# The copies of the turned attention weights shared between VectorE and ScalarE, with every engine's order of work written anew

## The chip, the cores and the metric

The kernel runs on the 8 cores of one Trainium2 chip. Each core takes 2 of the 16 batch elements through the whole network, and nothing passes between cores. The metric is the device time of the slowest core in microseconds (us). TensorE (PE) multiplies matrices into PSUM, VectorE (DVE) and ScalarE (ACT) read PSUM, GpSimd (POOL) works on SBUF, and SyncE (SP) issues the DMAs.

## The reference

The input x is (16, 128, 128): batch, token, channel. Four blocks are added to it, each with a gate:

```
x = x + tanh(g_xattn[0]) * L0_xattn(layernorm(x), ctx)   # top-32 cross-attention, FiLM, long convolution, feed-forward
x = x + tanh(g_ffn[0])   * L0_ffn(layernorm(x))          # 8 experts, top 2
x = x + tanh(g_xattn[1]) * L1_xattn(layernorm(x), ctx)   # 16-head cross-attention to 77 context rows
x = x + tanh(g_ffn[1])   * L1_ffn(layernorm(x))          # a transformer of 6 layers

# L1_ffn, each of its 6 layers:
q, k, v = split(shift_tokens(x) @ Wqkv)                  # 16 heads of 64
q, k = l2norm(q) * qs, l2norm(k) * ks, both rotated with a length scale
x = softmax(q k^T * 8, inside a window of 32..64 tokens) v @ Wo + x
x = (a * gelu(gate)) @ W2 + b2 + x                       # a, gate from layernorm(shift_tokens(x)) @ W1 + b1
```

All matrices of the transformer are float32.

## The kernel before

Every engine has one in-order queue, written out by hand as a list of calls of small functions; each function waits on semaphores for what it needs and then issues its few instructions. There is no planner at run time: the order of these lists is the order of the work. An engine that waits holds everything behind it in its list.

**Before the transformer.** The first block builds the convolution's kernel from its parameters (`wave_turned`, `row_sines` on POOL; `row_cosines`, `rows_summed` on DVE; `kernel_rows`, `kernel_placed` on PE), while `x0_in`, `x0_top` and others do the top-32 attention. The experts follow (`expert_up`, `expert_down` on PE, `expert_gelu` on ACT, `expert_acc` on DVE, `route_top` on DVE for the routing), then the second cross-attention, for element 0 and then element 1: `x1_scores` (PE), `x1_softmax_in` (DVE), `x1_exp` (ACT), `x1_softmax` (DVE), `x1_probs` (POOL, half of the heads), `x1_probs_turned` (PE), `x1_probs_out` (ACT and DVE), `x1_outputs` (PE), `x1_out` (DVE). `layer_tables` on POOL makes the rotary tables, 2 of them for each layer (2 instructions each).

**The transformer.** It works on 12 units (`UNITS`), 6 layers of 2 elements; unit n is element n % 2 in layer n // 2, so unit n needs the result of unit n - 2. One loop turn of every engine carries pieces of up to four units, `new`, `mid`, `old` and `late`. In the order of the data a unit passes:

- `next_turned` or `down_turned` (PE): its input, turned, arrives in PSUM; `x_out_turned` (ACT, L1282) copies it.
- `rows_of(n, x, half)` (PE, L1036): queries (x = 0) and keys (x = 1) in two halves each; `squared` (ACT, L1290) takes their squares and `multiplied` (DVE, L1606) their products with the tables; `turned` (POOL, L639) adds the two products. The banks of PSUM are shared: the keys' rows wait until the queries' products are made.
- `squares_summed` (PE, L1052), `norms_inverted` (DVE, L1613 to L1622, eleven instructions in a chain): the norms; `values` (PE, L1043) and `values_out` (ACT, L1259); `key_norms_spread`, `query_norms_turned` (PE, L1061, L1068); `keys_normed` (DVE, L1640).
- `scores` (PE, L991, L997): 16 heads in four head groups g, two banks of pA (g = 0, 1) and two of pB (g = 2, 3).
- `maxima(n, g)` (DVE, L1669, L1673), `exps(n, g)` (ACT, L1297, four instructions), `sums_inverted(n, g)` (DVE, L1685), `probs(n, g)` (POOL, L644), `probs_turned(n, g)` (PE, L1074): softmax by head group; the weights are turned by PE into the group's own bank.
- `probs_turned_out(n, g)` (ACT, L1305): the turned weights of one group, 128x512, copied out of PSUM. `outputs(n, j)` (PE, L1088) needs groups 2j and 2j + 1.
- `attended_out` (ACT, L1311), `projected` (PE, L1095), `attended` (DVE, L1692), `shifted` (PE, L1101, L1102), `moments_out` (DVE), `root_of_variance` (POOL, L657), `normed` (DVE, L1646), `normed_turned` (PE, L1117), `normed_out` (DVE), `gate_up` and `linear_up` (PE, L972, L979), `gelus` (ACT, L1271), `gated` (DVE, L1663), `down` (PE, L1022) and `x_out` (DVE, L1679): the rest of the layer. `attended_kept` (POOL, L651) keeps a copy.

`identb` and `band` are the mask that `scores` puts into the banks first. `gelu_table` and `exp_table` (ACT) load the tables of functions ahead of their use.

## Time and profile before

| | us |
|---|---|
| median of 3 runs | 474.62 (473.65 to 475.89) |
| profiled execution, own time | 475.43 |
| span of its slowest core (core 2) | 473.5 |
| spans of the other cores | 467.9 to 471.4 |
| mean granted TensorE clock of core 2 | 0.96 |
| busy in the span: PE, DVE, ACT, POOL | 360.0, 294.6, 276.6, 182.1 |

### The profile page before, as it was taken

The numbers are of one execution on the slowest core, as the hardware profiler recorded it, in microseconds if no ns is written. First come the engines' busy times: TensorE is split into PE (matmuls) and PEld (weight loads), VectorE is DVE, ScalarE is ACT, GpSimd is POOL, SyncE is SP. The second block draws the span as 40 slices with busy tenths as digits, with TensorE's granted clock in tenths as the row PEclk, the third lists the DMA queues.
The fourth block names the chain that finished last, engine by engine and source line by source line (L and its number), as shares of the span: only waits on it lengthen the run. The fifth ranks groups of instructions, "written<-read, shape, count | busy, mean of one in ns | idle before, by whom it ended". The sixth has DMA issues, their size and how long they took to land.

```text
span 473.5 us, 10304 instructions; the slowest of 8 cores (467.9 to 473.5 us)
## 1 busy us (share of the span) xinstructions
PE 360.0 (76%) x3692; PEld 290.0 (61%) x3704; DVE 294.6 (62%) x792; ACT 276.6 (58%) x809; POOL 182.1 (38%) x191
## 2 busy tenths in 40 slices
PE   0161934698987869889897979797989898888584
PEld 0021823398874658667676767676767677676473
DVE  0879676535365766575757576767676667676502
ACT  4942100266563348494949595858585867767652
POOL 0128101314342725463636354454534252515220
PEclk9999999999898798999999999999999999999955
DMA  6995000000006000000600041003200230000000
GB/s 125 291 325 214 5 1 0 0 1 3 2 0 228 0 2 1 2 1 1 226 6 1 1 171 61 1 1 112 119 1 1 70 161 1 0 2 3 0 1 11
DMA packets 4165, 25.53 MB, mean 54 GB/s; under 512 B 939, under 2 KB 2196, under 8 KB 3092
## 3 DMA queue, kind: packets, MB, share of 16 engines
q1 hardware_dynamic: 4116, 24.88, 15.6%
q8 instruction: 30, 0.49, 0.4%
q14 instruction: 19, 0.16, 0.1%
HBM read 24.75 MB, written 0.13 MB: 53 GB/s over the span
## 4 chain that ended last, share of the span: by engine, by line
PE 42%; issue 22%; POOL 14%; DVE 12%; ACT 6%; DMA 2%; SPq 1%; POOLq 0%; DVEq 0%; ACTq 0%
PE pA L997 5%; ACT arena L1297 4%; PE pD L1095 4%; PE pC L1043 4%; POOL arena L644 4%; PE pD L1088 4%; DVE arena L1606 4%; POOL arena L639 3%; PE pD L972 2%; PE pC L1052 2%; PE pD L890 2%; PE pC L1061 2%; PE pD L979 2%; PE pB L900 2%; DVE mx L1669 2%
## 5 line engine op out<-in xcount | busy, mean ns | idle before, releaser
L644 POOL TENSOR_TENSOR arena<-arena,rsum 128x512 f32<-128x512 f32 x48 | 49.5, 1039 | 83.8 <-DVE rsum L1685 83.5
L639 POOL TENSOR_TENSOR arena<-arena 128x512 f32<-128x512 f32 x48 | 60.9, 1270 | 25.5 <-DVE arena L1606 25.5
L1036 PE MATMUL pC<-xsT,WL 128*128 128x128 f32 x384 | 52.9, 287 | 17.8 <-DVE arena L1606 13.0
L1036 PEld LDWEIGHTS pC<-xsT,WL 128*128 128x128 f32 x384 | 46.7, 195 | 24.4 <-issue 20.8
L1606 DVE TENSOR_TENSOR arena<-pC,tables 128x1024 f32<-128x1024 f32 x48 | 56.6, 1219 | 5.8 <-ACT arena L1290 5.8
L1297 ACT ACTIVATE arena<-pA,nm,rq 128x128 f32<-128x128 f32 x96 | 43.0, 474 | 2.4 <-DVE nm L1673 2.4
L1297 ACT ACTIVATE arena<-pB,nm,rq 128x128 f32<-128x128 f32 x96 | 43.4, 493 | 0.0
L1669 DVE TENSOR_REDUCE mx<-pA 128x4 f32<-128x512 f32 x24 | 16.5, 688 | 23.9 <-PE pB L997 23.9
L1259 ACT COPY arena<-pC 128x512 f32<-128x512 f32 x24 | 14.7, 611 | 23.8 <-PE pC L1043 23.8
L1271 ACT ACTIVATE gate<-pD,LC 128x128 f32<-128x128 f32 x36 | 10.6, 365 | 30.6 <-PE pD L972 30.6
L1290 ACT ACTIVATE arena<-pC 128x512 f32<-128x512 f32 x48 | 26.8, 620 | 2.7 <-PE pC L1036 2.7
L997 PEld LDWEIGHTS pA<-arena 32*128 32x128 f32 x384 | 22.4, 186 | 5.1 <-issue 5.1
L1095 PE MATMUL pD<-WL,arena 128*128 128x128 f32 x192 | 25.4, 287 | 0.0
L1088 PE MATMUL pD<-arena 128*64 128x128 f32 x384 | 25.3, 288 | 0.0
L1043 PE MATMUL pC<-WL,xsT 128*128 128x512 f32 x48 | 25.3, 608 | 0.0
L651 POOL TENSOR_TENSOR x_attended_b<-x_attended,B 128x128 f32<-128x128 f32 x12 | 5.5, 454 | 51.3 <-DVE x_attended L1692 51.3
L997 PE MATMUL pA<-arena 32*128 32x128 f32 x384 | 24.6, 276 | 0.0
L997 PE MATMUL pB<-arena 32*128 32x128 f32 x384 | 24.6, 276 | 0.0
L1095 PEld LDWEIGHTS pD<-WL,arena 128*128 128x128 f32 x192 | 23.1, 197 | 2.2 <-ACT arena L1311 1.9
L1452 ACT ACTIVATE arena<-pD,CO 128x128 f32<-128x128 f32 x64 | 18.1, 368 | 10.7 <-PE pD L890 6.2
L1074 PE MATMUL pB<-ident_sb,arena 128*128 128x128 f32 x96 | 17.1, 304 | 9.3 <-POOL arena L644 9.3
L1088 PEld LDWEIGHTS pD<-arena 128*64 128x64 f32 x384 | 22.3, 144 | 2.2 <-issue 2.2
(323 smaller groups left out, 931.9 us busy)
## 6 DMA issues: line engine op xcount, KB each, us to landing
WL<-w_l SPq DMA_DIRECT2D x6, 2624.0 KB, 11.4
arena<-mw SPq DMA_DIRECT2D x1, 2048.0 KB, 17.9
WL<-mw SPq DMA_DIRECT2D x1, 2048.0 KB, 23.7
W<-w SPq DMA_DIRECT2D x1, 972.0 KB
R<-r SPq DMA_DIRECT2D x1, 840.0 KB, 11.8
W<-w SPq DMA_DIRECT2D x1, 568.0 KB, 13.3
rope_sb<-rope SPq DMA_DIRECT2D x1, 384.0 KB
B<-l_b SPq DMA_DIRECT2D x1, 384.0 KB
```

The costliest lines, as they stand in the source:

```text
L639: pool.tensor_tensor(r[:, 4 * x + 1 + half, :], r[:, 4 * x + 1 + half, :], r[:, 4 * x + 3 * (1 - half), :], ALU.add).then_inc(done[f"{name ...
L644: pool.tensor_tensor(prob[:, 4 * g:4 * g + 4, :], prob[:, 4 * g:4 * g + 4, :], rsum[:, in_group(g)].unsqueeze(2).to_broadcast([T, 4, T]), ...
L997: ins = pe.matmul(group(g)[:, 128 * c:128 * c + 128], r[at, 1 + half, c, :], r[at, 5 + half, c, :], start=False, stop=(c == 3 and half == ...
L1036: ins = pe.matmul(bank[name][:, 128 * c:128 * c + 128], weight(n, W_QKV + x * INNER + 512 * half + 128 * c, 128), xsT[:], start=True, stop ...
L1043: pe.matmul(bank[f"v{j}"], xsT[:], weight(n, W_QKV + 2 * INNER + 512 * j, 512), start=True, stop=True).then_inc(done[f"v{j}"], 1)
L1088: ins = pe.matmul(bank[f"O{j}"][o:o + E, at:at + T], v[:, n % 2, E * h:E * h + E], probT[:, h, :], start=True, stop=True)
L1095: ins = pe.matmul(bank["y"], oT[:, c, :], weight(n, W_O + D * c, D), start=(c == 0), stop=(c == 7))
L1290: act.activation(sq[:, 2 * x + half, :], bank[name[0] + name[1]], ACT.Square).then_inc(done[name[0] + "sq" + name[1]], 1)
L1297: ins = act.activation(prob[:, h, :], group(g)[:, 128 * (h % 4):128 * (h % 4) + 128], ACT.Exp, bias=nm[:, h:h + 1], scale=rq[:, n % 2, h:h ...
L1452: ins = act.activation(gT[e % 2][:, c, :], pD[:, e % 2, 128 * c:128 * c + 128], ACT.Gelu, bias=co("mb1", 4 * e + c))
L1606: dve.tensor_tensor(out_, src, tab, ALU.mult).then_inc(done[f"{name}m{b}"], 1)
L1669: dve.tensor_reduce(mx[:, in_group(g)], chunks(group(g)), AX.X, ALU.max).then_inc(dve_own.sem, dve_own.step("done"))
```

## The change

A function `probs_turned_out(n, g)` of the same form is added to VectorE; the loops call it there for groups 1 and 3, and on ScalarE for groups 0 and 2. Beside that, the order of calls is written anew on POOL, PE, ACT and DVE, from the first block to the last loop turn. No instruction is added or left out. On PE and ACT the loop is cut at another place, so that pieces which stood at the end of one turn stand at the start of the next.

```diff
 # VectorE
+            def probs_turned_out(n, g):
+                dve.wait_ge(done[f"PT{g}"], n + 1)
+                dve.wait_ge(done[f"O{g // 2}"], n)
+                dve.tensor_copy(probT[:, 4 * g:4 * g + 4, :], chunks(group(g))).then_inc(done[f"p{g}"], 1)
...
             row_factors()
+            row_cosines()
             x0_in(1)
-            row_cosines()
...
             route_centre(1)
-            route_top(1)
             expert_acc(0, 5)
             expert_acc(0, 6)
-            route_weights(1)
+            route_top(1)
             expert_acc(0, 7)
             x1_in(0)
+            x1_centre(0)
+            route_weights(1)
             route_acc(1)
-            x1_centre(0)
...
+            x1_softmax_in(1)
+            x1_softmax(1)
             x1_next_centre(0)
-            x1_softmax_in(1)
+            x1_probs_out(1)
             multiplied(0, 0, 1)
             multiplied(0, 0, 0)
-            x1_softmax(1)
+            multiplied(0, 1, 1)
             multiplied(0, 1, 0)
-            multiplied(0, 1, 1)
-            x1_probs_out(1)
             norms_inverted(0)
...
                 if mid < UNITS:
+                    maxima(mid, 3)
+                    maxima(mid, 0)
+                    maxima(mid, 2)
+                    sums_inverted(mid, 3)
+                if new < UNITS:
+                    multiplied(new, 0, 1)
+                if mid < UNITS:
                     maxima(mid, 1)
-                    maxima(mid, 2)
-                    maxima(mid, 0)
+                    sums_inverted(mid, 0)
+                if new < UNITS:
+                    multiplied(new, 0, 0)
+                if old < UNITS:
+                    x_out(old)
+                if mid < UNITS:
                     sums_inverted(mid, 1)
                 if new < UNITS:
-                    multiplied(new, 0, 0)
-                    multiplied(new, 0, 1)
+                    multiplied(new, 1, 1)
                 if mid < UNITS:
+                    probs_turned_out(mid, 3)
                     sums_inverted(mid, 2)
-                    maxima(mid, 3)
-                    sums_inverted(mid, 0)
-                if old < UNITS:
-                    x_out(old)
+                    probs_turned_out(mid, 1)
                 if new < UNITS:
                     multiplied(new, 1, 0)
-                    multiplied(new, 1, 1)
-                if mid < UNITS:
-                    sums_inverted(mid, 3)
-                if new < UNITS:
                     norms_inverted(new)
 # POOL
             context_spread(1)
-            layer_tables(0, 0)
             x1_probs(0)
-            layer_tables(0, 1)
-            layer_tables(1, 0)
             x1_root(1)
             x1_out_root(0)
+            layer_tables(0, 0)
+            layer_tables(0, 1)
+            x1_probs(1)
+            turned(0, 0, 1)
+            layer_tables(1, 0)
             turned(0, 0, 0)
-            turned(0, 0, 1)
-            x1_probs(1)
+            turned(0, 1, 1)
+            turned(0, 1, 0)
+            x1_out_root(1)
             layer_tables(1, 1)
-            turned(0, 1, 0)
-            turned(0, 1, 1)
+            probs(0, 3)
             later_tables(0)
-            x1_out_root(1)
+            turned(1, 0, 0)
+            later_tables(1)
             probs(0, 1)
+            probs(0, 0)
             probs(0, 2)
...
                 if mid < UNITS:
-                    probs(mid, 1)
-                if new < UNITS:
-                    turned(new, 0, 1)
-                if mid < UNITS:
-                    probs(mid, 2)
+                    probs(mid, 3)
                     probs(mid, 0)
                 if new < UNITS:
                     turned(new, 0, 0)
                 if mid < UNITS:
-                    probs(mid, 3)
+                    probs(mid, 1)
+                    probs(mid, 2)
+                if new < UNITS:
+                    turned(new, 0, 1)
+                if mid < UNITS:
+                    attended_kept(mid)
                 if new < UNITS:
                     turned(new, 1, 1)
                 if mid < UNITS:
-                    attended_kept(mid)
                     root_of_variance(mid)
                 if new < UNITS:
                     turned(new, 1, 0)
 # PE
             x1_scores(1)
+            x1_probs_turned(1, 0)
+            x1_probs_turned(1, 1)
             next_turned(0)
+            x1_outputs(1)
             rows_of(0, 0, 1)
...
-            x1_probs_turned(1, 1)
-            x1_probs_turned(1, 0)
             squares_summed(0)
-            x1_outputs(1)
-            values(0, 0)
             x1_projected(1)
...
+                if 0 <= late < UNITS:
+                    probs_turned(late, 2)
+                    outputs(late, 0)
+                    outputs(late, 1)
+                    projected(late, 0)
+                    projected(late, 1)
+                if old < UNITS:
+                    values(old, 0)
                 if 0 <= late < UNITS:
                     shifted(late)
...
                 if mid < UNITS:
+                    rows_of(mid, 0, 1)
                     rows_of(mid, 0, 0)
-                    rows_of(mid, 0, 1)
+                if old < UNITS:
+                    probs_turned(old, 3)
                 if 0 <= late < UNITS:
                     down(late)
                 if mid < UNITS:
+                    rows_of(mid, 1, 1)
                     rows_of(mid, 1, 0)
-                    rows_of(mid, 1, 1)
                 if old < UNITS:
                     probs_turned(old, 1)
-                    probs_turned(old, 2)
                     probs_turned(old, 0)
                 if mid < UNITS:
-                    values(mid, 0)
                     squares_summed(mid)
-                if old < UNITS:
-                    probs_turned(old, 3)
-                    outputs(old, 0)
-                    outputs(old, 1)
-                    projected(old, 0)
-                    projected(old, 1)
 # ACT
             x1_turned_out(1)
             x1_queries_out(1)
-            x_out_turned(0)
-            squared(0, 0, 1)
-            squared(0, 0, 0)
             x1_exp(1)
-            squared(0, 1, 1)
-            squared(0, 1, 0)
             x1_probs_out(1)
-            values_out(0, 0)
             x1_attended_out(1)
-            values_out(0, 1)
 
             for h in range(2, UNITS + 3):
                 new, mid, old, late = h, h - 1, h - 2, h - 3
-                if mid < UNITS:
-                    x_out_turned(mid)
+                if 0 <= late < UNITS:
+                    exp_table(late)
                 if old < UNITS:
-                    exps(old, 1)
-                if mid < UNITS:
-                    squared(mid, 0, 0)
-                    squared(mid, 0, 1)
+                    x_out_turned(old)
+                if 0 <= late < UNITS:
+                    exps(late, 3)
                 if old < UNITS:
-                    exps(old, 2)
-                    exps(old, 0)
-                if mid < UNITS:
-                    squared(mid, 1, 0)
-                    squared(mid, 1, 1)
+                    squared(old, 0, 1)
+                    squared(old, 0, 0)
+                if 0 <= late < UNITS:
+                    exps(late, 0)
+                    exps(late, 1)
                 if old < UNITS:
-                    exps(old, 3)
-                    probs_turned_out(old, 0)
-                    probs_turned_out(old, 1)
-                if mid < UNITS:
-                    values_out(mid, 0)
+                    squared(old, 1, 1)
+                if 0 <= late < UNITS:
+                    exps(late, 2)
                 if old < UNITS:
-                    probs_turned_out(old, 2)
-                    probs_turned_out(old, 3)
-                    attended_out(old, 0)
-                    attended_out(old, 1)
-                    gelu_table(old)
-                if mid < UNITS:
-                    values_out(mid, 1)
+                    squared(old, 1, 0)
+                if 0 <= late < UNITS:
+                    probs_turned_out(late, 0)
+                    probs_turned_out(late, 2)
+                    attended_out(late, 0)
+                    attended_out(late, 1)
+                    gelu_table(late)
                 if old < UNITS:
-                    gelus(old)
-                    exp_table(old)
+                    values_out(old, 0)
+                    values_out(old, 1)
+                if 0 <= late < UNITS:
+                    gelus(late)
```

In the experts, PE now issues `expert_down(0, e)` one place earlier against `expert_up`, and `x1_turned(0)`, `x1_queries(0)` and `x1_scores(0)` before `expert_down(1, 1)`.

## Rows read from the trace of the kernel before

**Rows 1.** Chain of waits, whole run: start, duration (us), engine, tile, line.
```profile
173.51 0.70 DVE mx L1669
...
297.01 0.70 DVE mx L1669
...
321.53 0.70 DVE mx L1669
```

**Rows 2.** One stretch: PE, PEld, DVE, ACT, POOL busy us (instructions), clock, DMA, GB/s.
```profile
297.00:321.50 24.50, 21.55 (x249) 17.32 (x252) 16.70 (x39) 17.43 (x52) 11.87 (x12) 1.00 0.01 1
```

**Rows 3.** Timeline of PE, one loop turn: start, us, instruction, [idle before, releaser].
```profile
289.11 0.43 PE L1101 MATMUL pD<-x_attended,shift_sb 128*128 128x64 f32 x2 [0.38 <-DVE x_attended L1692]
...
306.24 0.66 PE L1074 MATMUL pA<-ident_sb,arena 128*128 128x128 f32 x4 [0.34 <-POOL arena L644]
306.73 1.02 PE L1043 MATMUL pC<-WL,xsT 128*128 128x512 f32 x2
```

**Rows 4.** Timeline of DVE before the loop: start, us, instruction.
```profile
161.07 1.21 DVE L2063 COPY arena<-pD 77x1024 f32<-77x1024 f32 x1
```

**Rows 5.** Timeline of ACT, the same loop turn.
```profile
299.72 1.11 ACT L1290 ACTIVATE arena<-pC 128x512 f32<-128x512 f32 x2
...
304.21 1.12 ACT L1290 ACTIVATE arena<-pC 128x512 f32<-128x512 f32 x2
...
306.93 1.13 ACT L1305 COPY arena<-pA 128x512 f32<-128x512 f32 x2
```

**Rows 6.** Timeline of DVE, this loop turn and the end of the one before.
```profile
284.65 0.63 DVE L1615 TENSOR_SCALAR rnT<-ss 128x128 int32<-128x128 int32 x1
...
300.42 2.36 DVE L1606 TENSOR_TENSOR arena<-pC,tables 128x1024 f32<-128x1024 f32 x2 [0.37 <-ACT arena L1290]
...
303.47 0.74 DVE L1673 SCALAR_TENSOR_TENSOR nm<-mx,rq 128x4 f32<-128x4 f32 x1
```

**Rows 7.** Timeline of POOL, the same loop turn.
```profile
300.14 1.04 POOL L644 TENSOR_TENSOR arena<-arena,rsum 128x512 f32<-128x512 f32 x1 [5.95 <-DVE rsum L1685]
302.92 1.27 POOL L639 TENSOR_TENSOR arena<-arena 128x512 f32<-128x512 f32 x1 [1.74 <-DVE arena L1606]
```

**Rows 8.** Timelines of PE and POOL around the loop's start.
```profile
178.25 2.89 PE L1036 MATMUL pC<-xsT,WL 128*128 128x128 f32 x16 [2.02 <-DVE arena L1606]
...
190.72 1.82 POOL L618 TENSOR_SCALAR tables<-rope_sb,LC 128x256 f32<-128x256 f32 x2
```

**Rows 9.** Timelines of POOL, DVE and PE in the first block.
```profile
32.37 1.46 POOL L169 TENSOR_TENSOR N<-N,minus_half 128x1 f32<-128x1 f32 x1 [17.31 <-DVE N L162]
...
33.46 1.23 DVE L1711 TENSOR_TENSOR arena<-arena,tables 128x1024 f32<-128x1024 f32 x1
...
46.71 7.00 PE L798 MATMUL pC<-arena 128*16 128x8 f32 x256 [6.68 <-DVE arena L1711]
```

**Rows 10.** Timeline of PE in the experts.
```profile
116.51 1.13 PE L900 MATMUL pB<-WL,arena 128*128 128x128 f32 x8 [1.16 <-DVE XD L2022]
```

**Rows 11.** Timelines of DVE, ACT, POOL and PE, second cross-attention of element 1.
```profile
150.21 0.56 DVE L2040 TENSOR_REDUCE arena<-pB 128x5 f32<-128x385 f32 x1 [2.13 <-PE pD L937]
...
152.29 1.09 DVE L2045 TENSOR_TENSOR tables<-pD,arena 128x385 f32<-128x385 f32 x2
...
154.97 1.23 ACT L1478 ACTIVATE tables<-tables 128x1232 f32<-128x1232 f32 x1
...
156.23 1.44 DVE L2052 TENSOR_REDUCE arena<-tables 128x16 f32<-128x1232 f32 x1 [0.58 <-ACT tables L1478]
...
158.17 1.79 POOL L628 TENSOR_TENSOR tables<-tables,arena 128x616 f32<-128x616 f32 x1
...
158.94 1.99 PE L948 MATMUL pD<-ident_sb,tables 128*77 128x128 f32 x8 [1.24 <-DVE tables L2057]
...
163.74 1.08 PE L958 MATMUL pB<-arena 77*32 77x128 f32 x32
163.79 0.29 DVE L1613 TENSOR_SCALAR ss<-pC 128x128 f32<-128x128 f32 x1 [1.51 <-PE pC L1052]
```

More of the change, by code:

```diff
@@ L2144, in _ @@
             f0_out(1)
+            expert_acc(0, 4)
             route_in(1)
-            expert_acc(0, 4)
             route_centre(1)
-            route_top(1)
             expert_acc(0, 5)
             expert_acc(0, 6)
-            route_weights(1)
+            route_top(1)
             expert_acc(0, 7)
             x1_in(0)
+            x1_centre(0)
+            route_weights(1)
             route_acc(1)
-            x1_centre(0)
             expert_acc(1, 0)
             expert_acc(1, 1)
+            x1_softmax_in(0)
             expert_acc(1, 2)
-            x1_softmax_in(0)
             expert_acc(1, 3)
             expert_acc(1, 4)
+            x1_softmax(0)
             expert_acc(1, 5)
-            x1_softmax(0)
             expert_acc(1, 6)
@@ L2184, in _ @@
             query_norms_out(0)
+            maxima(0, 3)
             maxima(0, 1)
@@ L2187, in _ @@
             maxima(0, 0)
-            maxima(0, 3)
+            sums_inverted(0, 3)
+            multiplied(1, 0, 1)
             multiplied(1, 0, 0)
+            probs_turned_out(0, 3)
+            sums_inverted(0, 0)
             sums_inverted(0, 1)
-            multiplied(1, 0, 1)
+            multiplied(1, 1, 1)
             sums_inverted(0, 2)
-            sums_inverted(0, 0)
+            probs_turned_out(0, 1)
             multiplied(1, 1, 0)
-            multiplied(1, 1, 1)
-            sums_inverted(0, 3)
             norms_inverted(1)
```

72 lines of the change are left out of this document (34 added, 38 removed).

## The prediction

> **What bounds the kernel now.** I read the spans of the cores first (in the table above), then the chain of waits, then the timelines of the four engines through one loop turn and through the stretch before the loop. The chain shows the same event, the first `maxima` after `scores`, at 297.01 and at 321.53 [rows 1]: a loop turn lasts 24.5 us. The same event of unit 0 stands at 173.51, so about 173 us lie before the loop's rhythm and eleven turns follow. Within a turn PE is busy 21.6 of 24.5 us, ACT 17.4, DVE 16.7, POOL 11.9 [rows 2]: PE sets the pace, and its order is what counts. I call the end of `scores` S (296.98) and the end of `projected` Y.
>
> From Y to S, PE waits only once, 0.38 us for DVE's `attended` before `shifted` [rows 3]; Y is thus 288.73 and the way from Y to S 8.25 us. From S to the next Y (313.25) are 16.27 us. There, PE waits for the softmax: ACT's exponentials, DVE's reciprocals and POOL's multiplications. The last such wait ends at 306.24, when POOL has released group 0 [rows 3], and from there to Y PE works without a break: two `probs_turned`, `values` 0, `squares_summed`, `outputs`, `projected`.
>
> **The loop after the change.** The two copies on DVE first. The trace has no 128x512 copy on DVE; the nearest row is the 77x1024 copy out of PSUM, 1.21 us [rows 4], so about 0.65 each, and between 0.6 and 1.2. In the new list they lie behind `multiplied(1, 1)` and `sums_inverted` 2. The norms of the next unit can begin at S + 12, about as now (S + 11.9), and what needs them comes at Y + 2.4, some 2.9 us after their end. The first of them finds its group turned long before (PE does it by S + 4.9); the second waits for `probs_turned` of group 1 at S + 10.1, with the last product of the keys and the norms queued behind it on DVE, and `outputs` 0 waiting for it on PE, which is busy elsewhere until S + 12.15. I cost the copies at 0; without that cover it is 1.3 us a turn.
>
> Now S to Y with the new lists. A group of exponentials takes 1.75 us on ACT (299.72 to 304.21 holds two groups and two `squared` of 0.5 each), a pair of `squared` about 1.0 [rows 5]; `multiplied` 1.2 [rows 6]; `probs` 1.04 and `turned` 1.27 [rows 7]. Group 3 goes first: exponentials from S + 1.0 to 2.75, `squared` of the queries to 3.75, group 0 to 5.5, group 1 to 7.25. DVE makes the products of query half B by 4.65 and, after the sum of group 0, half A by 6.95. POOL: `probs` 3 ends at 4.2 (PE has waited 1.2 for it, with `down` and the keys' rows queued behind, and `x_out` waiting for `down`, which DVE asks for only at 6.9), `probs` 0 at 6.95, `turned(0, 0)` at 8.3, `probs` 1 at 9.35. Then PE turns groups 1 and 0 until 10.6, sums squares until 11.6, turns group 2 (released at 11.05) until 12.15, and with 3.9 for `outputs` and `projected` Y lies at S + 16.05: 0.2 less than now. From Y to S, `values` 0, of some 0.9 us [rows 3], now stands ahead of `shifted`. It fills the wait of 0.38 and costs the other 0.5; `moments_out`, `root_of_variance` and `normed` move with it but stay ahead of PE, and `turned(1, 1)` fits on POOL before the root. The turn becomes 24.5 - 0.2 + 0.5 = 24.8. Bounds: PE cannot do better than the release of group 2 plus what follows it, 24.35; with every step on POOL 0.3 later, 25.1. Ten turns: +3.0, from -1.5 to +6.
>
> **The first turn.** The POOL list puts two `later_tables` of 1.82 us each [rows 8] between `probs(0, 3)` and `probs(0, 1)`. Group 1 is then released at S + 10.6 rather than 9.35 and groups 0 and 2 one and two multiplications later; Y slips by 1.7 against the other turns. Now the first turn has 0.9 more than the others, and loses this. With the longer way from Y, +1.1 (0 to 2.5).
>
> **The first block.** `x0_in(1)` moves behind `row_cosines`, two DVE multiplications of some 1.2 us [rows 9]: its root on POOL, which starts at 32.37 now, starts 2.5 us later. That root took 1.46 us, as it ran against these multiplications and had to wait for the first; it saves some 0.9 by coming after them. `wave_turned`, `row_sines`, `rows_summed` and `kernel_rows` follow in one chain with nothing to spare (PE waited 6.68 us for it), and DVE later stands idle for `kernel_rows`, so +1.6 (0.9 to 2.5).
>
> **The experts.** PE's waits there are short (1.16 us for `expert_acc` at 116.51 [rows 10]). `route_top` moved back, and the second cross-attention of element 0 interleaved earlier, remove that one and the half clock behind it, but the softmax then holds up `expert_acc(1, 2)`. Stepping through the lists with the present durations I get the end of `x1_scores(1)` at 148.0 instead of 150.2: -2.2 (-4 to 0). `x1_root(1)` now waits for POOL's tables for only 0.3 us, so nothing more comes from the tables' move.
>
> **The second cross-attention of element 1.** This is the largest term. Now, PE fills the time of that softmax with unit 0's rows, and DVE puts their products between the two halves of the softmax; `norms_inverted(0)` starts at 163.79 [rows 11], 13.6 us after `x1_scores(1)`. In the new lists, PE issues `x1_probs_turned(1, ...)` and ACT `x1_attended_out(1)` ahead of `x_out_turned(0)`, so unit 0 cannot begin until element 1's attention is done. Serially, with the durations of these rows [rows 4, 11]: `x1_softmax_in` 3.1 (six instructions, 150.21 to 153.4), exponential 1.23, sum and reciprocal 1.7, POOL 1.79, two turns on PE at the lower clock, 1.8 from start to start, DVE's copy 1.21, `x1_outputs` 1.08, two copies on ACT 0.6, handovers 0.4: 14.7. From `x_out_turned(0)`, first rows 0.95, square 0.6, two `multiplied` 2.4, rows and square of the second key half, in part hidden, 0.7, two more `multiplied` or, for PE, the squares' sum, 2.4: 7.0. So 21.7 where there were 13.6: +8.1 (7 to 10, the upper end with the rows at half clock too).
>
> **Norms against POOL.** Then `norms_inverted(0)` meets POOL. The trace shows such meetings: the second instruction of the norms took 0.63 us at 284.65, and a tiny DVE instruction 0.74 at 303.47, which ended just as POOL's `turned` of 302.92 did, at 304.2 [rows 6, 7]. DVE waited until POOL had finished. In the new list POOL has a table, `turned(0, 0, 0)`, `turned(0, 1, 1)` and `turned(0, 1, 0)` in a row just there. If each of the eleven dependent steps can lose the turn to POOL, three POOL instructions of 1.27 come in between: +3.6; if only the first is held, +0.4. The tiny instruction at 303.47 reads two operands from SBUF like nine of the eleven, so I take +3.6 (0.4 to 3.8). The Trainium skill ("SBUF — State Buffer", "SBUF: two separate sides") calls the pair of ports of DVE and POOL an exclusive lock held for a whole instruction, and counts a DVE instruction with two SBUF inputs among those that need it; by that rule the sum is the one with 3.6, by the held first instruction alone it would be 3.2 less. Behind the norms, unit 0's way to S(0) loses an idle stretch, 9.7 us from 163.79 to 173.5, 3.5 of it the norms; now 5.3 behind them: -0.9.
>
> **The end** has the same instructions in another order of groups; PE turns two groups back to back before the last: +0.3 (-0.3 to 1).
>
> Sum: 1.6 - 2.2 + 8.1 + 3.6 - 0.9 + 1.1 + 3.0 + 0.3 = +14.6. The profiled execution's own 475.43 gives 490.0; it lies 0.8 above the median, so for the median 474.62 + 14.6 = 489.2.
>
> **The rivals.**
> - *The norms go through and the turn keeps its length*: only the serial attention costs. 489.2 - 3.2 - 3.0 = 483.0. For it: only the first step of the norms is seen held now. Chance 0.10.
> - *The clock falls in the loop.* The granted clock is 1.00 now throughout the turn [rows 2]; in the loop's first turn, after PE had waited 2.02 us, it fell to 0.50, and sixteen `rows_of` multiplications took 2.89 us instead of about 2.0 [rows 8], with the `probs_turned` behind them some 1.7 us in all. The new turn has waits of 1.2, 0.55 and 1.4 us after S where there are 0.4, 0.9 and 0.75. If each of ten turns lost 1.7: 506. Against it: the waits are shorter than 2 us each. Chance 0.08.
> - *ACT paces the loop, and the kernel gets faster.* Two copies of some 0.62 us (one and its drain; a pair takes 1.13) [rows 5] leave ACT's queue; if the chain exponentials, copies, `outputs` set the turn, it falls by 1.24, to 23.3, in eleven turns -13.6. Against the other terms (+10.5 without the first turn's) that gives 471.5. It decides from a turn of 23.5. Against it: ACT is idle 7 of 24.5 us, and PE's last wait ends on POOL, not on a copy. Chance 0.05.
> - Something between, a turn shorter by 0.9: about the same as before, 0.05.
>
> **The numbers.** The forecast, 489.2, has 0.72. Its own range, with the bounds of the terms taken together (the loop's ±4 and the others' ±3.5 in quadrature): 483 to 495. For 8 in 10 I take 480 to 496, which leaves out the falling clock, the faster loop and what lies between (0.18). Half a percent is about what a measurement can tell from no change. Faster by over 0.5% 0.05, within 0.05, slower 0.90.
>
> **What would show it.** From `x1_scores(1)` to the first norms, a gap on PE of some 8 us, and unit 0's rows not before 160; then the steps of the first norms with POOL's `turned` between them; S(0) near 184 rather than 173.5; turns of 24.8 with the first near 26.5; in the turn `values` 0 ahead of `shifted` and no wait there, and a wait of PE before the turn of group 3. I am wrong if PE turns out to be held elsewhere between S and Y (a turn under 24.3 or over 25.1), if the norms run in 3.5 us, or if S(0) comes before 178.

## The result, and the profile after

The changed kernel is slower: a median of 496.5 us in 4 runs against 475.3 of the kernel before on the same chip. The ratio is 1.042 (95% interval 1.035 to 1.050); one of the runs, 520.5, was in the slower state, in which the cores of a die run longer at a lower clock, and counts in the median but not in the ratio. On the 474.6 of the prediction, 1.042 is 494.6. The forecast was 489.2, from 480 to 496: the direction and the place of the largest loss were right, the size was some 5.4 us short.

The profiled execution took 496.34, its slowest core (core 7) a span of 494.5. I set that beside core 2 of the kernel before, span 473.5, and go by the prediction's steps, in us; the whole duration of a step stands in brackets. On core 7 everything in the first block starts 1.35 later (ACT's first cosine); that is not the change.

| step | predicted | measured |
|---|---|---|
| first block, up to `kernel_rows` | +1.6 | +0.9 |
| experts, up to the start of `x1_scores(1)` | -2.2 | -2.1 |
| `x1_scores(1)` itself | 0 | +0.9 |
| end of `x1_scores(1)` to the first norms | +8.1 (21.7) | +9.8 (23.4) |
| first norms | +3.6 (7.1) | +2.6 (6.1) |
| norms to S(0) | -0.9 (5.3) | +3.0 (9.2) |
| first loop turn | +1.1 | +1.5 |
| ten turns | +3.0 | +4.5 |
| behind S(11) | +0.3 | -1.3 |

The measured rows and the 1.35 add up to 21.15, for the 21.0 between the two spans. Three rows are partly differences between the two cores and not the change. The last one is taken up further below. `x1_scores(1)` itself takes 2.3 to 4.5 on the cores of either kernel (median 3.9 before, 3.7 after). And the experts' -2.1 holds against cores 2 and 6 of the kernel before only: there the clock fell behind the wait of 1.16 us at 116.51, and on the other six cores it did not. Core 2, then core 0 of the kernel before (window, then busy time and instructions of PE, PE's weight loads, DVE, ACT and POOL, then the granted clock, DMA share and GB/s):

```profile
116.00:122.00 6.00, 4.96 (x28) 4.75 (x29) 3.15 (x16) 3.43 (x8) 1.63 (x3) 0.72 0.00 0
116.00:122.00 6.00, 5.46 (x46) 5.04 (x46) 3.49 (x16) 3.92 (x12) 1.04 (x2) 1.00 0.00 0
```

Counted from ACT's first cosine, `x1_scores(1)` starts at 122.5 on cores 2 and 6 of before, at 120.0 to 120.5 on its other cores, and at 120.4 to 121.7 (median 121.3) on the cores of the changed kernel. Against six of eight cores, then, `x1_scores(1)` starts some 0.9 later, which is what the first block loses, and the experts' new orders gain nothing.

The three rows that matter most hold on every core. From the scores' end to the norms the changed kernel takes 22.5 to 24.7 (before mostly 13.4 to 13.8), for the norms 6.0 to 6.1, and from the norms to S(0) 8.1 to 9.3 (before 5.8 to 6.2).

The stretches of the changed kernel, core 7, in the same columns:

```profile
151.00:166.00 15.00, 5.19 (x54) 4.37 (x54) 8.00 (x11) 2.67 (x4) 2.36 (x2) 0.61 0.00 0
166.00:175.00 9.00, 7.26 (x67) 6.57 (x68) 5.25 (x6) 2.39 (x4) 3.53 (x4) 0.83 0.00 0
175.00:181.00 6.00, 1.97 (x5) 0.67 (x5) 5.66 (x12) 1.28 (x3) 3.25 (x3) 0.86 0.00 0
181.00:190.00 9.00, 7.75 (x81) 5.76 (x81) 2.73 (x8) 0.00 (x0) 2.38 (x3) 0.52 0.01 2
...
241.00:267.00 26.00, 22.73 (x256) 18.49 (x248) 17.13 (x41) 16.65 (x50) 11.90 (x12) 0.93 0.30 105
...
291.00:316.00 25.00, 21.73 (x276) 17.93 (x268) 17.05 (x41) 16.66 (x50) 11.89 (x12) 1.00 0.33 109
```

The clock is at 0.52 in the 9 us ahead of S(0): the lower level nearly throughout. PE's timeline of the same stretch says what came before it (start, duration, in brackets the wait and what ended it):

```profile
148.18 3.03 PE L937 MATMUL pD<-tables,arena 128*128 128x385 f32 x4
159.40 1.99 PE L948 MATMUL pA<-ident_sb,tables 128*77 128x128 f32 x8 [8.19 <-POOL tables L628]
161.18 1.59 PE L948 MATMUL pD<-ident_sb,tables 128*77 128x128 f32 x8
...
165.85 3.59 PE L1036 MATMUL pC<-xsT,WL 128*128 128x128 f32 x16 [0.63 <-ACT xsT L1283]
...
180.74 2.07 PE L1061 MATMUL pC<-rnT,key_heads_sb 128*128 128x128 f32 x8 [4.03 <-DVE rnT L1615]
182.60 0.42 PE L1068 MATMUL pC<-ident_sb,rnT 128*128 128x128 f32 x1
184.28 1.01 PE L991 MATMUL pA<-band_sb,identb_sb 128*128 128x512 bf16 x2 [1.25 <-issue]
```

PE waits 8.19 us for the softmax, as foretold, and 4.03 us for the norms. What stands behind a wait is slow: the sixteen multiplications of `rows_of` take 3.59 (2.05 in a loop turn at clock 1.00), the key norms 2.07 (1.05). The scores run from 184.28 to 189.7, 5.5 us where the loop needs 2.9. This I had not counted.

DVE's and POOL's timelines at the first norms:

```profile
174.58 0.29 DVE L1606 TENSOR_SCALAR ss<-pC 128x128 f32<-128x128 f32 x1
174.91 0.94 DVE L1608 TENSOR_SCALAR rnT<-ss 128x128 int32<-128x128 int32 x1
175.88 1.25 DVE L1611 TENSOR_TENSOR rh<-rnT 128x128 f32<-128x128 f32 x1
177.17 1.23 DVE L1613 SCALAR_TENSOR_TENSOR rh<-rh,ss 128x128 f32<-128x128 f32 x1
178.44 0.29 DVE L1615 SCALAR_TENSOR_TENSOR rnT<-rh,rnT 128x128 f32<-128x128 f32 x1
...
189.88 0.69 DVE L1662 TENSOR_REDUCE mx<-pB 128x4 f32<-128x512 f32 x1 [3.94 <-PE pB L997]
```

```profile
172.71 1.82 POOL L618 TENSOR_SCALAR tables<-rope_sb,LC 128x256 f32<-128x256 f32 x2
174.50 3.75 POOL L639 TENSOR_TENSOR arena<-arena 128x512 f32<-128x512 f32 x3
```

POOL's three `turned` fill 174.50 to 178.25. The step that reads PSUM (174.58) goes through in 0.29; the next three are held, each until one `turned` ends, and lose 0.71 + 0.96 + 0.94 = 2.6. From 178.44 on a step takes 0.29 again.

A loop turn of PE, with DVE's copies in it:

```profile
292.92 2.05 PE L1036 MATMUL pC<-xsT,WL 128*128 128x128 f32 x16 [0.37 <-ACT xsT L1283]
296.02 0.66 PE L1074 MATMUL pB<-ident_sb,arena 128*128 128x128 f32 x4 [1.06 <-POOL arena L644]
...
298.88 1.13 PE L1036 MATMUL pC<-xsT,WL 128*128 128x128 f32 x8 [0.64 <-DVE arena L1599]
301.14 1.09 PE L1074 MATMUL pA<-ident_sb,arena 128*128 128x128 f32 x8 [1.13 <-POOL arena L644]
302.16 1.08 PE L1052 MATMUL pC<-arena,heads_sum_sb 128*32 128x128 f32 x32
```

```profile
300.86 0.68 DVE L1678 COPY arena<-pB 128x512 f32<-128x512 f32 x1
...
301.83 0.69 DVE L1678 COPY arena<-pA 128x512 f32<-128x512 f32 x1 [0.21 <-PE pA L1074]
```

This turn is 24.4 us, 0.1 less than before. But three of core 7's ten turns last 26.0 to 26.3, such as that from 241.26:

```profile
250.59 1.56 PE L1074 MATMUL pA<-ident_sb,arena 128*128 128x128 f32 x8 [1.13 <-POOL arena L644]
252.08 1.94 PE L1052 MATMUL pC<-arena,heads_sum_sb 128*32 128x128 f32 x32
```

From the start of the turns of group 1 to the end of the squares' sum it is 3.43 instead of 2.10, behind the same wait. Each core has one to three such turns in ten, at various places, 20 of 80 in all; in the kernel before, no core has one.

### The profile page after: what moved, and what is told of

It reads as the page before. It is cut to its first block, busy times and chain, and to the rows that moved or that the text cites. A ratio compares the mean times of both kernels' runs of the same rounds, so it can differ in the third digit from the quotient of the medians.

```text
span 494.5 us, 10314 instructions; the slowest of 8 cores (488.8 to 494.5 us)
## 1 busy us (share of the span) xinstructions
PE 362.4 (73%) x3704; PEld 293.1 (59%) x3704; DVE 307.0 (62%) x816; ACT 266.3 (54%) x784; POOL 179.9 (36%) x191
## 4 chain that ended last, share of the span: by engine, by line
PE 47%; issue 18%; POOL 12%; ACT 12%; DVE 9%; DMA 1%; POOLq 0%; SPq 0%; ACTq 0%; DVEq 0%
ACT arena L1298 7%; PE pD L1095 4%; PE pD L1088 4%; PE pA L997 4%; PE pC L1043 4%; POOL arena L639 3%; POOL arena L644 3%; PE pA L1074 3%; PE pC L1052 3%; DVE arena L1599 3%; PE pD L890 2%; PE pD L972 2%; PE pB L900 2%; PE pC L1061 2%; PE pD L979 2%
## 5 line engine op out<-in xcount | busy, mean ns | idle before, releaser
L1599 DVE TENSOR_TENSOR arena<-pC,tables 128x1024 f32<-128x1024 f32 x48 | 58.6, 1222 | 13.4 <-ACT arena L1291 13.4
L1036 PEld LDWEIGHTS pC<-xsT,WL 128*128 128x128 f32 x384 | 47.1, 197 | 17.4 <-issue 13.8
L1662 DVE TENSOR_REDUCE mx<-pB 128x4 f32<-128x512 f32 x24 | 16.5, 687 | 26.6 <-PE pB L997 26.6
L1291 ACT ACTIVATE arena<-pC 128x512 f32<-128x512 f32 x48 | 28.5, 616 | 5.2 <-PE pC L1036 5.2
L1074 PE MATMUL pA<-ident_sb,arena 128*128 128x128 f32 x96 | 17.0, 333 | 16.2 <-POOL arena L644 16.2
L997 PEld LDWEIGHTS pA<-arena 32*128 32x128 f32 x384 | 24.0, 198 | 5.5 <-issue 5.5
L997 PE MATMUL pA<-arena 32*128 32x128 f32 x384 | 26.3, 289 | 0.0
L997 PE MATMUL pB<-arena 32*128 32x128 f32 x384 | 26.3, 289 | 0.0
L1074 PEld LDWEIGHTS pA<-ident_sb,arena 128*128 128x128 f32 x96 | 13.1, 168 | 18.9 <-POOL arena L644 18.9
L997 PEld LDWEIGHTS pB<-arena 32*128 32x128 f32 x384 | 24.0, 198 | 0.0
```

Source lines behind the costliest of these rows:

```text
L997: ins = pe.matmul(group(g)[:, 128 * c:128 * c + 128], r[at, 1 + half, c, :], r[at, 5 + half, c, :], start=False, stop=(c == 3 and half == ...
L1036: ins = pe.matmul(bank[name][:, 128 * c:128 * c + 128], weight(n, W_QKV + x * INNER + 512 * half + 128 * c, 128), xsT[:], start=True, stop ...
L1074: ins = pe.transpose(group(g)[:, 128 * i:128 * i + 128], prob[:, 4 * g + i, :], ident[:])
L1291: act.activation(sq[:, 2 * x + half, :], bank[name[0] + name[1]], ACT.Square).then_inc(done[name[0] + "sq" + name[1]], 1)
L1599: dve.tensor_tensor(out_, src, tab, ALU.mult).then_inc(done[f"{name}m{b}"], 1)
L1662: dve.tensor_reduce(mx[:, in_group(g)], chunks(group(g)), AX.X, ALU.max).then_inc(dve_own.sem, dve_own.step("done"))
```

## The experiments

The first `maxima` of each unit splits every run into the same four parts. All values are medians over the eight cores (us). The cores start up to 2 us apart, for reasons that are not the change's, so S(0) is counted from ACT's first cosine of the first block, which comes at 23.9 to 26.1. Medians of S(0) scatter by about 1 us all the same: e6 differs from the changed kernel in nothing ahead of S(0). "Long" counts turns over 25.5 among the 80 of all cores (ten on each).

| run | ratio to before (95%) | S(0) from the cosine | first turn | ten turns | long |
|---|---|---|---|---|---|
| before | 1 | 147.3 | 25.3 | 245.1 | 0 |
| changed | 1.042 (1.035 to 1.050) | 162.0 | 27.0 | 249.5 | 20 |
| e1_order_back | 1.008 (1.005 to 1.012) | 148.1 | 27.3 | 248.7 | 18 |
| e12_serial_in_before | 1.029 (1.022 to 1.035) | 161.3 | 25.1 | 245.1 | 0 |
| e2_copies_alone | 0.999 (0.997 to 1.001) | 147.2 | 25.3 | 246.2 | 0 |
| e10_copies_on_act | 0.992 (0.989 to 0.996) | 147.7 | 24.2 | 242.9 | 0 |
| e3_pe_filled | 1.043 (1.041 to 1.045) | 162.2 | 27.8 | 247.9 | 15 |
| e5_pe_filled_whole | 1.034 (1.030 to 1.037) | 156.9 | 27.2 | 249.5 | 21 |
| e6_loop_filled | 1.031 (1.027 to 1.035) | 162.9 | 28.4 | 244.8 | 0 |
| e4_table_earlier | 1.039 (1.037 to 1.041) | 161.3 | 27.8 | 248.0 | 15 |
| e7_first_turn | 1.005 (1.003 to 1.008) | 148.0 | 24.4 | 249.5 | 24 |
| e8_turn_0_earlier | 0.991 (0.987 to 0.994) | 147.7 | 24.2 | 243.4 | 0 |
| e9_first_block_back | 0.989 (0.985 to 0.993) | 147.4 | 24.2 | 243.3 | 0 |
| e11_stretch_filled | 0.989 (0.986 to 0.993) | 146.7 | 24.2 | 243.4 | 0 |

### Is it the order around the second cross-attention?

e1_order_back, shown on PE (ACT, DVE and POOL alike):

```diff
             x1_scores(1)
-            x1_probs_turned(1, 0)
-            x1_probs_turned(1, 1)
             next_turned(0)
-            x1_outputs(1)
             rows_of(0, 0, 1)
...
             rows_of(0, 1, 0)
+            x1_probs_turned(1, 1)
+            x1_probs_turned(1, 0)
             squares_summed(0)
+            x1_outputs(1)
             x1_projected(1)
```

> The changed kernel with only the order around the second cross-attention of element 1 put back as it was before (unit 0's rows, squares and products ahead of that attention on all engines, POOL's list up to the loop too); first block, experts and loop stay as changed. Against 496.5 of the changed kernel: if the loss sits in this stretch (from the scores to the first norms 13.6 instead of 23.4 us, the norms 3.5 instead of 6.1, behind them 6.2 instead of 9.2), S(0) comes 15.4 us earlier and the time is 481. If the serial attention alone is due to this order, and the slow norms and the low clock stay, 487. If the loss sits in the loop's new order or in the first block, nothing moves: 496.

Measured: 479.6 us, S(0) 13.9 earlier, the norms from 163.40 to 167.0 on core 6. e12_serial_in_before makes the opposite edit, on the kernel before:

> The kernel before with nothing but the changed order around the second cross-attention of element 1 on all four engines (its attention first, then unit 0's rows); first block, experts, copies and loop as before. If that order alone makes the main loss, whatever the loop does, S(0) comes 14 to 16 us later and the time is 489 to 491. If it needs the other edits (the experts' new order ahead of it, or the changed loop behind it), less: 475 to 483.

Measured: 488.5 us, S(0) 14.0 later, 22.5 us from the scores' end to the norms on core 7. The order is both needed and enough for about 14 us, whatever stands around it. Some 4 us stay in e1 (ratio 1.008), above all in the first turn and the loop.

### Do the copies cost or give anything?

e2_copies_alone, DVE's loop (two lines leave ACT's):

```diff
                     sums_inverted(mid, 3)
+                    probs_turned_out(mid, 1)
+                    probs_turned_out(mid, 3)
                 if new < UNITS:
                     norms_inverted(new)
```

> The kernel before with nothing but the two copies of groups 1 and 3 moved to DVE, behind the last reciprocal and ahead of the next unit's norms; all other orders as before. My theory: ACT's copies are not what PE waits for, so nothing is gained; copy 3 has to wait for PE's turn of group 3 (end 309.28), so the norms begin near 310.1 instead of 308.83, end near 313.8, and attended, behind them on DVE, starts some 0.5 us after Y instead of at once: a turn of 24.8 to 25.1 instead of 24.5, 479 to 482 instead of 475.2. Rival, ACT paces the loop: turn 23.3, 462. Rival, the copies are free in any place: 475.

Measured: 476.1 beside 475.8, turn 24.62 instead of 24.51. DVE's and PE's timelines, core 4:

```profile
311.50 0.69 DVE L1683 COPY arena<-pB 128x512 f32<-128x512 f32 x1 [1.44 <-PE pB L1074]
312.11 0.28 DVE L1611 TENSOR_SCALAR ss<-pC 128x128 f32<-128x128 f32 x1
...
315.50 0.28 DVE L1696 TENSOR_TENSOR x_attended<-pD,XD 128x128 f32<-128x128 f32 x1
```

```profile
315.84 0.43 PE L1101 MATMUL pD<-x_attended,shift_sb 128*128 128x64 f32 x2 [0.47 <-DVE x_attended L1696]
```

The mechanism is the expected one, its price lower: in this place the copies push the norms straight up to `attended`, and PE's wait ahead of `shifted` becomes 0.47 instead of 0.38 [rows 3]. (The norms lost nothing to POOL this time, which gave 0.4 back.) That ACT has two copies less gains nothing: a turn is 0.1 longer. e10_copies_on_act asks the same of the new order, on the best version so far (below):

```diff
 # ACT
+                    probs_turned_out(late, 3)
                     probs_turned_out(late, 0)
+                    probs_turned_out(late, 1)
                     probs_turned_out(late, 2)
```

> The kernel with the second cross-attention, the first turn and group 0's turn put right (0.9905 of the kernel before), with the two copies of groups 1 and 3 back on ACT, in the order 3, 0, 1, 2 behind its last square, and none on DVE. If the copies are off the path on either engine, as the prediction costed them, the turn stays within 0.1 of 24.3 and the time within 1 us of 470. If moving them to DVE is what lets PE go on early (outputs would wait for ACT's queue of four copies of 0.6), the turn grows by 0.5 to 1.2 and the time to 475 to 483.

Measured: 0.992 beside 0.991, ten turns 0.5 shorter. On core 2, ACT copies three groups by 306.9, in the time in which PE sums squares and turns group 2. Moving the two copies, which the change is named after, is thus worth at most 0.1 us a turn in either of the two orders tested. The 21 us are lost by the orders of work: e8 below keeps the copies on DVE and is faster than the kernel before.

### Is the slow PE behind its waits slow because it waited?

e3_pe_filled adds transposes of a constant that nobody reads:

```diff
             x1_scores(1)
+            busy(pA[:, 0, 128:256], 24)
             x1_probs_turned(1, 0)
...
                     values(old, 1)
+                    if old == 0:
+                        busy(pA[:, 1, 0:128], 16)
                     key_norms_spread(old)
```

> The changed kernel with transposes that nobody reads put into two waits of PE: 24 behind the second cross-attention's scores (where PE waits 8.19 us) and 16 ahead of the first key norms (where it waits 4.03 us). If the stretch behind the norms is long because the granted clock has fallen to half after these waits, the scores of unit 0 take 2.9 instead of 5.6 us, the key norms 1.05 instead of 2.07, the first sixteen rows 2.0 instead of 3.59: S(0) 4 to 6 us earlier, 490.5 to 492.5 instead of 496.5. If those matmuls are slow for another reason: 496.5, or more if the added transposes run longer than the waits.

Measured: 495.3 us, outside the 490.5 to 492.5 of the expectation, and S(0) within the scatter of the changed kernel's (162.2 and 162.0). The added transposes took 2.78 and 1.91 us, so the waits kept 5.57 and 2.31, and the rows still took 3.75. The key norms became fast (1.16 here, and on six of eight cores), the scores in part. With so few of them the run decides nothing. e5_pe_filled_whole has 68, 32 and, ahead of the scores, 10:

> As the kernel with 24 and 16 added transposes, but with as many as the waits hold at the duration measured there (24 took 2.78 us, 16 took 1.91): 68 in the wait of 8.19 us behind the second cross-attention's scores, 32 in the wait of 4.03 us ahead of the key norms, and 10 ahead of unit 0's scores. In the first such run the wait had 5.57 and 2.31 us left, the turns and rows behind the first still ran at half the granted clock (1.99 and 3.75 us), the key norms took 1.16 instead of 2.07 and the scores 4.6 instead of 5.6. If PE's own idleness is what makes the rest slow: first turn 1.0 to 1.2, sixteen rows 2.0, scores 2.9 us, S(0) 4 to 6 us earlier than in the changed kernel, 490.5 to 492.5. If only part of the stretch depends on it, as the first such run says so far, 494 to 496. If the added transposes run past the waits, 497 to 500.

Measured: 490.5 us, as expected, and S(0) 5.1 earlier, on every core. PE's timeline, core 4:

```profile
151.12 7.59 PE L1122 MATMUL pA<-ident_sb 128*128 128x128 f32 x68
159.48 1.10 PE L948 MATMUL pA<-ident_sb,tables 128*77 128x128 f32 x8 [0.77 <-POOL tables L628]
...
164.53 2.02 PE L1036 MATMUL pC<-xsT,WL 128*128 128x128 f32 x16 [0.63 <-ACT xsT L1293]
...
178.12 1.16 PE L1061 MATMUL pC<-rnT,key_heads_sb 128*128 128x128 f32 x8 [0.53 <-DVE rnT L1625]
...
180.75 0.59 PE L991 MATMUL pA<-band_sb,identb_sb 128*128 128x512 bf16 x2 [0.27 <-issue]
```

```profile
151.00:166.00 15.00, 12.61 (x134) 11.63 (x133) 8.00 (x11) 2.98 (x5) 3.30 (x3) 1.00 0.10 40
```

With PE busy the granted clock stays at 1.00 on this core; on the others it is 0.89 to 1.00 in this stretch, where the changed kernel had 0.61, and 1.00 on all of them from there up to S(0). From the scores' end to the norms 20.7 us pass (20.7 to 22.0 over the cores), behind the norms 5.8 on every core: near my 21.7 and 5.3, which had the upper level for most of it. The Trainium skill ("TensorE: Matmul & The Clock Gate", "What's actually happening") says that activity releases the throttle and idleness brings it back; this run beside the changed kernel shows it, as nothing but unread work was added.

e6_loop_filled puts 8 such transposes ahead of the turns of groups 3 and 1 in each of the ten turns:

> The changed kernel with eight transposes that nobody reads (0.93 us by the duration measured for 24) in each loop turn's two longest waits of PE: ahead of the turn of group 3 (1.06 us) and ahead of the turn of group 1 (1.13 us). In the changed kernel one to four of ten turns are 1.6 us longer than the others, with the granted clock fallen behind one of these waits, and no turn of the kernel before is, where the longest wait is 0.93. If these waits make the clock fall, all ten turns come to 24.4 and the time to 492 to 494. If the clock falls for another reason, the long turns stay: 496.5. If the added work ends later than the waits did, each turn is longer by the excess.

Measured: 489.7 us, more gained than the expected 492 to 494. None of the 80 turns is long, ten turns take 244.8 instead of 249.5. The long turns thus come from PE's two waits; which of the two it is, or whether it takes both, is not shown, as both were filled together. (Each core had one to three of ten long in the changed kernel, not up to four, as the expectation says. The first turn, which has no added work, was 1.4 longer: its granted clock was 0.88 instead of 0.94. Core 4 of the changed kernel has such a first turn too, of 28.4.)

### Are the first norms held by POOL's `turned`?

e4_table_earlier:

```diff
             layer_tables(0, 1)
+            layer_tables(1, 0)
             x1_probs(1)
             turned(0, 0, 1)
-            layer_tables(1, 0)
             turned(0, 0, 0)
```

> The changed kernel with one table of POOL (two instructions, 1.82 us) moved from between two turned to ahead of the second softmax's multiplication, where POOL is idle for 5.98 us. If the first norms are long because POOL's turned run between their steps, the turned now follow their products at once, at most one of 1.25 us is left between the norms' steps, and the norms take 4.0 to 4.8 instead of 6.1: 494.5 to 495.5 instead of 496.5, more if the clock falls less behind them. If the norms are long for another reason, 496.5. If the table in its new place holds up the softmax's subtractions on DVE, up to 1.8 later.

Measured: 493.9 us, S(0) 0.7 earlier. The time alone does not tell this run from the changed kernel (1.037 to 1.041 lies within 1.035 to 1.050), but the rows do. On core 6 two `turned` instead of three lie beside the norms, and two steps are held instead of three:

```profile
176.96 1.14 DVE L1608 TENSOR_SCALAR rnT<-ss 128x128 int32<-128x128 int32 x1
178.13 1.25 DVE L1611 TENSOR_TENSOR rh<-rnT 128x128 f32<-128x128 f32 x1
179.42 0.29 DVE L1613 SCALAR_TENSOR_TENSOR rh<-rh,ss 128x128 f32<-128x128 f32 x1
```

```profile
176.74 2.49 POOL L639 TENSOR_TENSOR arena<-arena 128x512 f32<-128x512 f32 x2 [0.72 <-DVE arena L1599]
```

The norms take 5.3 us on every core (5.25 to 5.36), where the changed kernel took 6.00 to 6.13, as one hold is gone and the two that are left cost 0.91 and 0.96. I had expected 4.0 to 4.8 with at most one `turned` left, and missed that. That the held steps end one by one with POOL's instructions holds here too.

### The first turn, and a version that beats both

e7_first_turn is e1 with POOL's and DVE's first turn in the order of the other turns. POOL's list up to the loop's second turn, in part:

```diff
             turned(0, 1, 1)
+            later_tables(0)
             x1_out_root(1)
             probs(0, 3)
-            later_tables(0)
+            probs(0, 0)
             turned(1, 0, 0)
-            later_tables(1)
             probs(0, 1)
-            probs(0, 0)
             probs(0, 2)
```

> The kernel with the order around the second cross-attention put back (479.6), and in the loop's first turn POOL's two later tables taken out from between probs 3 and the other probs (one ahead of the turn, one behind it), POOL and DVE in the order of the other turns. If these tables are what makes the first turn 27.3 us where it was 25.3 before, it falls to 24.9 to 25.4 and the time to 477.5. If the first turn is long because of the granted clock alone, or of its other orders, it stays at 27: 479.6.

Measured: 477.3 us, first turn 24.4 instead of 27.3. The order of POOL and DVE was the first turn's whole loss. What the tables do in it stands in e1's own trace, core 6, POOL and then PE:

```profile
177.24 1.83 POOL L618 TENSOR_SCALAR tables<-rope_sb,LC 128x256 f32<-128x256 f32 x2
...
180.28 1.83 POOL L618 TENSOR_SCALAR tables<-rope_sb,LC 128x256 f32<-128x256 f32 x2
182.07 3.04 POOL L644 TENSOR_TENSOR arena<-arena,rsum 128x512 f32<-128x512 f32 x3
```

```profile
183.16 2.11 PE L1074 MATMUL pA<-ident_sb,arena 128*128 128x128 f32 x8 [3.40 <-POOL arena L644]
185.21 1.84 PE L1052 MATMUL pC<-arena,heads_sum_sb 128*32 128x128 f32 x32
```

POOL's multiplications stand behind both tables. PE waits 3.40 us for the first of them (1.13 in e7), and what follows the wait runs at the lower level: the granted clock of this turn is 0.94, and 1.00 in e7. The share of DVE's order is not shown apart. e8_turn_0_earlier, on top of e7:

```diff
                     rows_of(mid, 1, 1)
+                if old < UNITS:
+                    probs_turned(old, 0)
+                if mid < UNITS:
                     rows_of(mid, 1, 0)
                 if old < UNITS:
                     probs_turned(old, 1)
-                    probs_turned(old, 0)
```

> The kernel before this one (order of the second cross-attention and first turn put back), and in the loop PE turns group 0 ahead of the rows of the second key half, in the 0.64 us for which it waited for DVE there. If PE's order sets the pace, the turn of group 1 and the squares' sum come 0.3 us earlier and a turn is 24.1 instead of 24.4: 3 us less, 474.5, and less still where the shorter waits keep the granted clock up (1.6 us for each turn that keeps it). If ACT's last square or POOL's multiplication sets it, the turn stays 24.4 and the time that of the kernel before this one.

Measured: 470.0 us beside 474.9 of the kernel before on the same chip: a ratio of 0.991 (0.987 to 0.994), about 1% below the kernel before and well below the changed one. PE's loop turn, core 5:

```profile
298.20 0.66 PE L1074 MATMUL pB<-ident_sb,arena 128*128 128x128 f32 x4 [1.00 <-POOL arena L644]
...
300.98 0.66 PE L1074 MATMUL pA<-ident_sb,arena 128*128 128x128 f32 x4 [0.57 <-POOL arena L644]
301.48 1.06 PE L1036 MATMUL pC<-xsT,WL 128*128 128x128 f32 x8
303.37 0.66 PE L1074 MATMUL pA<-ident_sb,arena 128*128 128x128 f32 x4 [0.84 <-POOL arena L644]
304.26 1.08 PE L1052 MATMUL pC<-arena,heads_sum_sb 128*32 128x128 f32 x32 [0.23 <-ACT arena L1293]
```

The turn itself gains only 0.1 and not the 0.3 expected, since ACT's last square now ends the wait (0.23); but the wait of 1.13 is split, and no turn is long any more: ten turns 243.4 instead of 249.5. e9_first_block_back undoes the first block's edit as well:

```diff
+            x0_in(1)
             row_cosines()
-            x0_in(1)
```

> The kernel with the second cross-attention, the first turn and group 0's turn put right (0.9905 of the kernel before, 470.0 beside 474.9), and DVE's first root of the second element ahead of the row cosines again, as before the change. Compared from the end of ACT's cosine and sine in the two traces, PE's kernel rows start 0.9 us later in the changed kernel (23.4 after 22.6). If that is what the move costs, S(0) comes 0.9 earlier and the time is 469.1. If the move costs what my prediction said, 468.4. If nothing waits for it, 470.0.

Measured: 469.7 us, and `kernel_rows` 22.3 us behind ACT's sine on the cores compared, instead of 23.2: the 0.9 that the change cost there. S(0) comes only 0.3 earlier, which lies within the scatter, and the time does not tell the two apart. e11_stretch_filled, the same with 13, 16 and 12 unread transposes ahead of the loop:

> The kernel with also the first block's order put back, and transposes that nobody reads in three waits of PE ahead of the loop: 13 ahead of the rows of the second key half (wait of 1.64), 16 ahead of the second cross-attention's turns (1.4 to 2.0), 12 ahead of unit 0's scores (1.4). If the clock follows PE's own work here too, the turns take 1.1 each instead of 1.99 and 1.91 and the rows 2.0 instead of 2.9, which lies partly on the way to the first norms: 0.5 to 1.5 us less than without them. If the way to the norms is DVE's alone, the same time.

Measured: 469.9, no gain in time. On every core the turns take 1.10 instead of 1.99, and the first norms come some 1.5 sooner behind the scores (12.2 instead of about 13.7). But there one step of the norms now meets a `turned` of POOL and takes 1.26 instead of 0.29, and the norms take 4.65 instead of 3.5. S(0) gains 0.7, which is no more than the scatter. The added work brought back the clock, then, and most of the gain was lost to POOL.

## Why the prediction was right, and where it fell short

- **The serial second cross-attention** was the largest term and is shown (e1, e12). Its 21.7 us were a sum of durations at the upper clock but for two turns; measured 23.4 (22.5 to 24.7 over the cores), and 20.7 to 22.0 with PE kept busy.
- **From the norms to S(0)** is the step that failed: "now 5.3 behind them: -0.9" became 9.2 on core 7, +3.0 (8.1 to 9.3 over the cores). I had weighed the falling clock as a rival of the loop alone and at one place of the serial stretch ("the upper end with the rows at half clock too"), and not behind the two waits that I myself predicted. Up to S(0) my terms add up to +10.2. The medians of the changed kernel, counted from the cosine, moved by +14.7, and with PE kept busy by +9.6 (e5). The 5.1 between these are about what the whole forecast was short. That the other differences of the table nearly cancel is luck.
- **Norms against POOL**: three holds, as predicted. The size was 2.6 for 3.6, as the three `turned` (3.75) began 0.4 ahead of the first held step, and the three steps' own 0.8 has to be taken off what is left. Each held step ends as one POOL instruction ends; the first waits only for the rest of one that already runs. The Trainium skill ("SBUF — State Buffer", "SBUF: two separate sides"), which the prediction drew on, says that whichever of the two engines starts first has the pair of ports for its whole instruction; these rows fit that. But the first held step, L1608, reads a single SBUF operand, and my reason for three holds, the two operands of nine of the eleven steps, does not cover it.
- **The loop**: in a turn that is not long, S to Y (15.9 for 16.05) and Y to S (8.5 for 8.75) were a little better than forecast, `values` 0 stands ahead of `shifted` without a wait, and PE waits ahead of group 3. The turn of 24.4 is thus shorter than before and not 0.3 longer: the +4.5 are the clock. The rival at 506 was right in kind, in one to three of ten turns instead of all (e6), and its reason for so small a chance, that the waits are shorter than 2 us each, did not hold. That +3.0 came near +4.5 is luck, and the sign of being wrong, "over 25.1", did appear, in 20 of 80 turns.
- **The first turn** (+1.5 for +1.1): the order of POOL and DVE, shown by e7, with the tables in the path by e1's rows and part of the loss in the clock behind PE's wait for them. **The copies** at 0: shown by e2 and e10. **The first block** at 0.9, not 1.6: I took POOL's shorter root off, but POOL's next instruction, 5.23 before, also took less, 4.50. Before it ran beside DVE's second multiplication of `row_cosines`, and now it comes behind it; that this is the reason is argued from these rows and not shown by a run.
- **The experts**: the -2.2 came out as -2.1 on the pair of cores compared, but core 2 of before is one of the two on which the clock fell there. Against the other six, nothing is gained.
- **The end**, +0.3, was -1.3 against core 2 of before, but the other cores of before have 27.0 to 27.9 us behind S(11) and core 7 of the changed kernel 28.1: +0.2 to +1.2 against them.

## What to carry to other kernels

A list of orders is priced by the waits that it makes on TensorE, and then by what the clock does behind these waits: here the second part was about 5 us in the stretch before the loop (e5) and 4.7 in its ten turns (e6). Ahead of a serial stretch, look for work of the next stage that can stand between its steps, as the kernel before did; in a loop, split a wait rather than leave one long one. When a change moves work between engines and rewrites the orders, test the two apart: the move can be worth nothing. And before a difference between two profiles is put down to the change, look at the other cores of both.

## What was unexpected of the hardware

- Waits of PE of 1.06 and 1.13 us, beside shorter ones of 0.37 and 0.64, in a loop turn that is busy otherwise were followed by the lower clock level in 20 of 80 turns, at 1.6 us each; eight unread transposes (1.04 us) in each of the two longer waits brought that to none. In the kernel before, the same wait of 1.16 us among the experts was followed by a lower clock (0.72 in 116 to 122 us) on two of eight cores.
- The norms' step that reads one SBUF operand and writes SBUF (L1608) was held by POOL like those with two: it took 0.94 and 1.14 instead of 0.23.
- A 128x512 copy out of PSUM takes 0.66 to 0.69 on DVE and 0.58 to 0.68 (mostly 0.59) on ACT.
